# Experts' weights split during the shared units, token counts on TensorE, and the causal mask fused into the row maximum

## What was changed

Seven things are changed together. (1) All eight routed experts' weights are split at units 0, 1, 2, 3, 5, 7, 8 and 9 with four raw buffers in place of two; the remainder of W1 and the rounded part of W2 come from DVE, the remainder of W2 from GpSimd, in part between its indirect transfers. (2) A split's save is issued two routed units later, behind the unit's loads. (3) The token counts over earlier tiles come from 16 more small matmuls that add into the same bank, and DVE's steps of summing go. (4) The choice of experts stands ahead of the shared units, the route matmuls behind the first layer of unit 1, and the places are released in two halves; `x_rows`' second copy is made by a DMA instead of 16 instructions of DVE. (5) `x_sorted` is filled with zeros in 5 long pieces for each partition, and the ids are bounded by a comparison with the experts' last rows instead of being reset in DRAM. (6) The copy of the routed output to SBUF moves from ACT to DVE. (7) A diagonal chunk's mask is added on DVE in the instruction that takes the maximum; its matmul goes.

```diff
@@ -92,9 +92,16 @@
     ROW = P + 1
     NO_TOKEN = 1 << 20
     SLOTS = 4
-    ROUTE_AT = 2
+    ROUTE_AT = 1
+    SHARE_AT = NU - 6
+    RAW = 4
+    FILLS = 5
+    FILL = ROUTED * GQ * ROW // FILLS
     RETURN_AT = {4: [0], 6: [1], 8: [2], 10: [3]}
-    EARLY = 3
+    EARLY = 4
+    SPLIT_AT = [0, 1, 2, 3, 5, 7, 8, 9]
+    LOW_AFTER = {6: S + 2, 10: S + 3, 18: S + 4, 28: S + 5}
...
         euler = sb("euler", [P, TILES])
         ident = sb("ident", [P, P])
         ident_b = sb("ident_b", [P, P], BF16)
-        mask_qk = sb("mask_qk", [P, P], BF16)
+        mask_qk = sb("mask_qk", [P, BANK], BF16)
...
@@ -234,14 +244,20 @@
 
         def split_at(e):
 
-            return slots[e] if e < S else split[:, e % 2, :]
+            if e < S or S + 2 <= e < S + 4:
+                return slots[e if e < S else e - S]
+            return split[:, e % 2, :]
+        def split_before(e):
+            return {S + 4: S, S + 5: S + 1, S + 6: S + 4, S + 7: S + 5}.get(e)
 
         def w1_raw(e):
 
-            return w_all[:, 4 + e % 2, :]
+            return w_all[:, e % RAW, :]
 
         def w2_raw(e):
-            return w_all[:, 6 + e % 2, :].rearrange("p (h d) -> p h d", d=P)
+            return w_all[:, RAW + e % RAW, :].rearrange("p (h d) -> p h d", d=P)
...
@@ -313,11 +330,13 @@
 
         def split_after(u):
 
-            if u < 2:
-                return [S + u]
-            if u == 4:
-                return [S + 2]
-            return [u - SHARED + S + EARLY] if SHARED <= u < SHARED + E - EARLY else []
+            return [S + e for e in range(E) if SPLIT_AT[e] == u]
...
@@ -350,15 +370,15 @@
             sp.dma_start(wdown[:], w_kv_down).then_inc(small_loaded, 16)
 
             def load_raw(e):
-                if e >= 2:
-                    sp.wait_ge(w1_lo_ready, e - 2 + 1)
-                    sp.wait_ge(w2_lo_ready, e - 2 + 1)
+                if e >= RAW:
+                    wait_w1_lo(sp, e - RAW)
+                    sp.wait_ge(w2_lo_ready, e - RAW + 1)
                 sp.dma_start(w1_raw(e), sW1[e] if e < S else W1[e - S]).then_inc(w1_loaded[e], 16)
                 src = sW2[e] if e < S else W2[e - S]
                 sp.dma_start(w2_raw(e), src.rearrange("(h p) d -> p h d", p=P)).then_inc(w2_loaded[e], 16)
 
             def save_split(e):
-                sp.wait_ge(w1_lo_ready, e + 1)
+                wait_w1_lo(sp, e)
                 sp.wait_ge(w2_lo_ready, e + 1)
                 sp.dma_start(w_split[e], split_at(e).bitcast(F32)).then_inc(w_saved[e], 16)
 
@@ -372,6 +392,8 @@
                 slot = slot_of(u)
                 if f == 0:
                     sp.wait_ge(w_saved[S + min(i, E - 1)], 16)
+                    if i < 2:
+                        sp.wait_ge(w_saved[S + 2 + i], 16)
...
@@ -388,17 +410,15 @@
                   .then_inc(xs_loaded[i % XS], 16)
 
             def load_units(f):
-                sp.wait_ge(placed, f + 1)
+                sp.wait_ge(placed, 3 * f + 3)
                 sp.wait_ge(x_scattered, 16 * TOP * TILES * (f + 1))
                 if f == 0:
                     sp.wait_ge(b_saved, 16)
                 for i in range(ROUTED):
                     load_unit(f, i)
-                    e = S + EARLY + i
-                    if f == 0 and e < ALL:
+                    e = S + EARLY + i - 2
+                    if f == 0 and i >= 2 and e < ALL:
                         save_split(e)
-                        if e + 2 < ALL:
-                            load_raw(e + 2)
 
             def load_back(f):
                 for i in range(ROUTED - 2, ROUTED):
@@ -410,16 +430,23 @@
                                      y_parts[at:at + BANK, :].rearrange("(a p) c -> p a c", p=P))\
                           .then_inc(y_back_loaded[g], 16)
 
-            for e in range(2):
+            def copy_rows(f):
+                sp.wait_ge(xn_ready, GROUPS * (2 * f + 1))
+                sp.dma_start(x_rows[:, :, 1, 0:P], x_rows[:, :, 0, 0:P]).then_inc(x_rows_ready, 16)
+            for e in range(RAW):
                 load_raw(e)
             sp.wait_ge(consts_ready, 1)
-            sp.dma_start(x_sorted.rearrange("(a p) c -> p a c", p=P),
-                         filling[:].rearrange("p (o c) -> p o c", o=1).broadcast_to([P, ROUTED * GQ, ROW]))\
-              .then_inc(x_filled, 16)
+            sp.dma_start(x_sorted.rearrange("(p a) c -> p (a c)", p=P).rearrange("p (n k) -> p n k", n=FILLS),
+                         xn_flat[:, 0:FILL].rearrange("p (o k) -> p o k", o=1).broadcast_to([P, FILLS, FILL]))              .then_inc(x_filled, 16)
             for e in range(S + EARLY):
                 save_split(e)
-                load_raw(e + 2)
-                if e == 0:
+                if e + RAW < ALL:
+                    load_raw(e + RAW)
+                if e == S - 1:
+                    copy_rows(0)
                     sp.wait_ge(b1T_ready, 1)
                     sp.dma_start(b_cols.rearrange("e p c -> p e c"), biases[:, S:ALL, :]).then_inc(b_saved, 16)
...
                                pattern=[[-1, P]], channel_multiplier=1).then_inc(pool_step, 1)
 
-            pool.affine_select(out=mask_qk[:], in_=mask_qk[:], compare_op=ALU.is_ge, fill=NEG, base=0,
+            pool.affine_select(out=mask_qk[:, BANK - P:BANK], in_=mask_qk[:, BANK - P:BANK], compare_op=ALU.is_ge, fill=NEG, base=0,
                                pattern=[[-1, P]], channel_multiplier=1).then_inc(pool_step, 1)
...
@@ -585,19 +612,30 @@
                 hi, lo, _, _ = parts(split_at(e))
                 pool.tensor_tensor(lo, w1_raw(e), hi.bitcast(F32), ALU.subtract).then_inc(w1_lo_ready, 1)
 
+            def round_w2(e):
+                pool.wait_ge(w2_loaded[e], 16)
+                pool.tensor_copy(parts(split_at(e))[2], w2_raw(e)).then_inc(w2_hi_ready, 1)
             def lo_w2(e):
-                pool.wait_ge(w2_hi_ready, e + 1)
+                if e < S:
+                    pool.wait_ge(w2_hi_ready, e + 1)
+                else:
...
 
             def scatter_x(f):
-                pool.wait_ge(placed, f + 1)
-                pool.wait_ge(x_rows_ready, f + 1)
-                pool.wait_ge(ids_reset if f else x_filled, 16)
                 for k in range(TOP):
+                    pool.wait_ge(placed, 3 * f + 1 + k)
+                    if k == 0 and f == 0:
+                        pool.wait_ge(x_filled, 16)
+                    if k:
+                        pool.wait_ge(x_rows_ready, 16 * (f + 1))
                     for a in range(TILES):
                         pool.indirect_dma_start(x_sorted, bass.IndirectOffsetOnAxis(place_u[:, k, a:a + 1], 0),
                                                 x_rows[:, a, k, :], None).then_inc(x_scattered, 16)
+                        if f == 0 and k * TILES + a + 1 in LOW_AFTER:
+                            lo_w2(LOW_AFTER[k * TILES + a + 1])
 
             def scatter_y(f, i):
...
-            rstd(0)
-            for e in range(S + EARLY):
-                lo_w1(e)
+            rstd(0, 0)
+            lo_w1(0)
+            rstd(0, 1)
+            round_w2(0)
+            rstd(0, 2)
+            lo_w2(0)
+            rstd(0, 3)
+            lo_w1(1)
+            round_w2(1)
+            lo_w2(1)
+            for e in range(S, S + 2):
                 lo_w2(e)
-                if e == 0:
-                    second_choice(0)
             scatter_x(0)
-            for e in range(S + EARLY, ALL):
...
+            second_choice(0)
+            for e in range(S + E - 2, ALL):
                 lo_w2(e)
             for i in range(ROUTED):
                 scatter_y(0, i)
             row_surroundings_A()
-            pool.wait_ge(xs_mm, ROUTED)
-            pool.dma_start(x_sorted[:, P:ROW].rearrange("(a p) c -> p a c", p=P),
-                           filling[:, P:ROW].rearrange("p (o c) -> p o c", o=1).broadcast_to([P, ROUTED * GQ, 1]),
-                           allow_slow_non_contiguous=True).then_inc(ids_reset, 16)
-            rstd(1)
+            for g in range(GROUPS):
+                rstd(1, g)
...
             pair_body(PAIRS - 1, last=True)
-            rstd(2)
+            for g in range(GROUPS):
+                rstd(2, g)
+            scatter_x(1)
             second_choice(1)
-            scatter_x(1)
             for i in range(ROUTED):
...
@@ -704,20 +746,10 @@
                     act.activation(xnT_hi[:, i % GROUPS * BANK:(i % GROUPS + 1) * BANK], bank[4][:], ACT.Copy)\
                        .then_inc(xs_rounded, 1)
...
-                def copy_tokens(i):
-                    n = f * ROUTED + i
-                    act.wait_ge(y_tok_mm, n + 1)
-                    if i >= 2:
-                        act.wait_ge(y_scattered[i % 2], scatters_of(f, i - 2))
-                    act.activation(y_tok[i % 2].rearrange("p a c -> p (a c)"), bank[5][:], ACT.Copy)\
-                       .then_inc(y_tok_copied, 1)
-                for u in range(NU + 2):
+                for u in range(NU):
...
-                        if u >= SHARED:
```

(180 more changed lines are left out.)

37 lines of the change are left out of this document (22 added, 15 removed).

## What the kernel has to compute

```python
x = L0_attn_x                                        # (1, 2048, 128), float32
x = x + 0.5 * ffn(layernorm(x))                       # FFN 0
x = x + attention(layernorm(x))                       # 16 causal heads of 64
x = x + 0.5 * ffn(layernorm(x))                       # FFN 1, same weights

def ffn(xf):                                          # 8 experts, top 2, 2 shared, hidden 512
    sh = gelu(einsum('td,sdh->sth', xf, sW1) + sb1)
    shared = (einsum('sth,shd->std', sh, sW2) + sb2).mean(axis=0)
    gates = xf @ rW + rb
    topk_vals, topk_idx = top_k(gates, 2)
    topk_probs = softmax(topk_vals)
    w = sum(topk_probs[:, :, None] * onehot(topk_idx), axis=1)
    h = gelu(einsum('td,edh->eth', xf, W1) + b1)
    y = einsum('eth,ehd->etd', h, W2) + b2
    return shared + einsum('te,etd->td', w, y)

def attention(x):
    kv = (x @ w_kv_down) @ w_kv_up
    q, k, v = heads(x @ w_q), heads(kv[..., :1024]), heads(kv[..., 1024:])
    att = softmax(where(causal, (q @ k.T) / 8, -inf))
    return (att @ v) @ w_out
```

## Baseline

| what | value |
|---|---|
| time, median of 3 runs | 1640.82 us (1639.85 to 1641.37) |
| time of the profiled execution | 1641.34 us |
| span of the profile | 1639.6 us |
| TensorE busy | 1339.9 us (82%) |
| VectorE busy | 1120.2 us (68%) |
| ScalarE busy | 1038.1 us (63%) |
| GpSimd busy | 433.0 us (26%) |
| 440 to 1410 us: TensorE, VectorE, ScalarE busy | 929.46, 797.77, 729.12 us of 970 |
| 115 to 250 us: TensorE, VectorE, ScalarE, GpSimd busy | 45.68, 31.15, 31.02, 20.51 us of 135 |
| 20 to 40 us: share of the DMA engines, rate | 1.07, 190 GB/s |

### One profiled run, no edit

The page is one execution under the profiler, slowest core; times in us unless marked ns, Lnnn a source line. Parts: engine busy times, 40 slices in busy tenths (PEclk is TensorE's granted clock), DMA queues, the critical chain, the costliest instruction groups (busy, mean ns, idle before and its releaser), DMA issues.

```text
span 1639.6 us, 20855 instructions
## 1 busy us (share of the span) xinstructions
PE 1339.9 (82%) x6368; PEld 931.1 (57%) x6368; DVE 1120.2 (68%) x2195; ACT 1038.1 (63%) x2082; POOL 433.0 (26%) x428
## 2 busy tenths in 40 slices
PE   5913329928999999999999999999999998855992
PEld 4702317715666666666666566566566565644771
DVE  6712124545978979979879779879879877653553
ACT  3712227713887786786886786786786777543771
POOL 3451034554220220320320320320320300161553
PEclk7957669957999999999999999999999999777996
DMA  9423335331110101101101101101101101014553
GB/s 190 165 73 103 109 137 194 127 57 31 35 35 15 38 22 27 39 22 24 42 10 35 43 8 37 44 8 36 43 8 37 38 9 65 1 44 169 187 179 86
DMA packets 84576, 105.42 MB, mean 64 GB/s; under 512 B 24329, under 2 KB 69571, under 8 KB 77026
## 3 DMA queue, kind: packets, MB, share of 16 engines
q1 hardware_dynamic: 78432, 95.59, 21.1%
q0 software_dynamic: 6032, 8.49, 1.7%
HBM read 62.63 MB, written 27.77 MB: 55 GB/s over the span
## 4 chain that ended last, share of the span: by engine, by line
PE 59%; issue 9%; DVE 9%; ACT 7%; DMA 7%; POOL 6%; SPq 2%; POOLq 0%; DVEq 0%; ACTq 0%
PE bank L1451 7%; PE bank L1378 6%; PE bank L1453 6%; PE bank L1452 6%; PE bank L1428 6%; PE bank L1429 6%; POOL x_sorted L599 4%; PE bank L1350 4%; DMA sums<-raw 2%; DMA xnT<-x_sorted 2%; DVE w_hi L1128 2%; PE bank L1275 2%; PE bank L1355 2%; PE bank L1276 2%; PE bank L1277 2%
## 5 line engine op out<-in xcount | busy, mean ns | idle before, releaser
L1128 DVE TENSOR_TENSOR w_hi<-hbuf,w_hi 128x512 fp32r<-128x512 f32 (+3 forms) x640 | 425.5, 665 | 100.6 <-ACT w_hi L795 58.1
L793 ACT ACTIVATE hbuf<-bank 128x512 f32<-128x512 f32 (+3 forms) x640 | 342.7, 535 | 222.3 <-PE bank L1429 107.0
L1064 DVE TENSOR_REDUCE max_part<-bank 128x1 f32<-128x512 f32 (+3 forms) x640 | 379.6, 604 | 63.7 <-PE bank L1381 35.9
L795 ACT ACTIVATE w_hi<-bank 128x512 fp32r<-128x512 f32 (+3 forms) x640 | 340.4, 532 | 0.0
L606 POOL DMA_INDIRECT y_parts<-xn,row_u x120 | 119.2, 994 | 125.4 <-ACT xn L712 93.5
L644 POOL TENSOR_TENSOR k_cross_B<-qk_stage,k_rows_B 64x512 fp32r<-64x512 f32 x32 | 42.0, 1313 | 385.8 <-ACT k_rows_B L744 385.7
L1451 PE MATMUL bank<-w_hi,w_lo 128*65 128x512 f32 (+1 forms) x320 | 128.7, 402 | 14.5 <-DVE w_hi L1128 12.9
L1295 PE MATMUL bank<-ident,xnT 128*128 128x128 f32 x120 | 21.6, 310 | 145.6 <-DMA xnT<-x_sorted 145.6
L1378 PE MATMUL bank<-w_lo,w_hi 65*128 65x512 f32 (+2 forms) x320 | 138.7, 446 | 1.5 <-DVE max_part L1064 0.7
L1428 PE MATMUL bank<-w_hi,w_lo 67*128 67x512 f32 (+1 forms) x320 | 127.2, 398 | 10.4 <-ACT w_hi L795 6.4
L1428 PE MATMUL bank<-q_rows_B,k_rows_B 128*128 128x512 f32 (+1 forms) x320 | 128.4, 401 | 1.6 <-ACT w_hi L795 0.6
(11 more groups left out here) (211 smaller groups left out, 2834.9 us busy)
## 6 DMA issues: line engine op xcount, KB each, us to landing
w_hi<-w_split SPq DMA_DIRECT2D x17, 1024.0 KB, 5.0
w_lo<-w_split SPq DMA_DIRECT2D x15, 1024.0 KB, 5.0
w_split<-split SPq DMA_DIRECT2D x8, 1024.0 KB, 4.9
xnT<-x_sorted SPq DMA_DIRECT2D x30, 258.0 KB, 5.2
qk_stage<-in_L_ffn_W SPq DMA_DIRECT2D x16, 256.0 KB, 5.6
qk_stage<-y_parts SPq DMA_DIRECT2D x16, 256.0 KB, 4.7
xnT_lo<-w_lo SPq DMA_DIRECT2D x8, 512.0 KB, 4.9
xnT_hi<-w_hi SPq DMA_DIRECT2D x8, 512.0 KB, 6.5
```

Source lines behind the costliest of these rows:

```text
L793: act.activation(prob[:, n % 2, 0:width], bank[n % 2][:, 0:width], ACT.Exp, scale=SCALE)
L795: act.activation(prob_hi[:, n % 4, 0:width], bank[n % 2][:, 0:width], ACT.Exp, scale=SCALE)\
L1064: dve.reduce_max(max_part[:, i, part:part + 1], bank[ring[c % len(ring)]][:, 0:width], axis=AX.X)\
L1128: dve.tensor_tensor(prob_lo[:, n % 2, 0:width], prob[:, n % 2, 0:width], prob_hi[:, n % 4, 0:width].bitcast(F32), ALU.subtract).then_inc(p ...
```

## Timing with the edit

Change in run time: -7.1%.

The changed kernel takes 1525.12 us, the median of 4 runs (1524.84 to 1525.76), against 1641.09 us for the kernel before in the same comparison. The ratio is 0.9293, with a 95% interval of 0.9276 to 0.9309: 116 us faster.

What follows compares the result with a forecast made beforehand. The prediction took FFN 0's routed units as bound by a loop between engines and transfers, and TensorE as nearly always busy in attention. It summed 89 + 15 + 12 + 8 = 124 us, or 1517 us, and predicted 1518 us, range 1490 to 1545 us.

Steps and rivals of the forecast that it cites:

- the largest term: FFN 0's routed stage: near 115 us instead of 203.8 us, 89 us less.
- the other three: Earlier first tokens in FFN 0 (15 us) and FFN 1 (12 us), and attention's mask matmuls (8 us).
- The loop in FFN 0's first routed units: FFN 0's routed units: 25.3 us a unit through DVE and POOL's split and SP's queue; its end saves 89 us.
- out of the way: FFN 0's routed units: saves and raw loads no longer impede a unit's loads, part of the 89 us.
- FFN 0's first tokens: FFN 0's scatters begin 15 us sooner: DVE chooses experts earlier and sums no counts, but waits for two POOL splits.
- FFN 1's first tokens: FFN 1, where nothing else is in the way: first tokens come 12 us earlier.
- The mask: Attention: 256 mask matmuls of about 0.07 us hold TensorE 18 us; half is counted as kept, given as 8 us.
- The prediction's way to a slower kernel: Attention bound by DVE, FFN 0's units near 22 us: about 1650 us; chance of slower by over 0.2%: 0.02.

## Afterwards

### Why the prediction was right, and where its steps were not

It forecast 1518 us, faster, in a range of 1490 to 1545 us; measured were 1525.12 us, 116 us less than before. Its sum was 124 us in four terms. It came within 7 us because misses offset each other: the largest term gave 17 us less than forecast, and the other three together gave 45 us where 35 us were forecast.

The main cause of the 116 us is a wait in the queue that issues the transfers: in FFN 0's first five routed units the next unit's loads stood behind a save that waited for late work, 100.7 us in five waits. With only the saves, and the raw loads behind them, moved back by two units, the kernel before took 1567.54 us instead of 1640.97 us, 73 us less.

**The loop in FFN 0's first routed units, forecast 89 us, measured 72 us.** The prediction read that the first five units took 25.3 us each in a loop through the split of weights and SP's queue, that FFN 1's units without splits showed the pace to come, and that the loop would go. That held: the fifteen units went from 193.1 to 121.3 us between first and last turned tokens, 71.4 us of it in the first five. The size was off by 17 us, since the first five come at 11.0 us each, not at FFN 1's 7.3 us. For the most part this is a wait that the sum left out: VectorE waits twice, 9.8 us in all, for the saves of experts 4 and 5, which the change issues behind the loads of units 2 and 3. With these saves ahead of all loads, five units took 43.4 us instead of 55.0 us and the kernel 1514.87 us. The rest, 8.7 us a unit instead of 7.3 us, is open. So the phrase of the prediction that saves are taken "out of the way" of the loads was wrong for these two: the saves themselves were needed soon.

**What in the change broke the loop.** The prediction credited the splits' move under the shared units, first of all. It is enough, but not needed. In the kernel before, SP's queue held the save of expert 3 between the loads of units 0 and 1; the save waited for a split at the end of unit 0's work, so each unit's load began when the unit before was done, five waits of 100.7 us in all. Moving only the queue's order by two units, saves and raw loads, with all splits where they were, gave 1567.54 us against 1640.97 us, 73 us, and left 14.1 us of this wait. Moving the splits and keeping the old order gave 0.9238 of the time before; the change, with both, gives 0.9293. The bound was a position in a queue, not the work of splitting.

**FFN 0's first tokens, forecast 15 us, measured 16.6 us, for the most part for other reasons.** The prediction gave as causes that VectorE chooses experts earlier and sums no counts. The earlier choice gave nothing here: with the choice and the places put back in the changed kernel, the first tokens of FFN 0 were turned at 103.96 us instead of 103.61 us. Yet even there the first places were ready at 46.85 us, and in the kernel before at 61.54 us. The trace of before shows on GpSimd and TensorE what held the shared units up ahead of them:

```profile
35.75 2.90 POOL L581 TENSOR_TENSOR stat<-euler,stat 128x16 f32<-128x16 f32 x1 [8.92 <-DVE stat L974]
38.62 1.26 POOL L586 TENSOR_TENSOR w_lo<-qk_stage,w_lo 128x512 fp32r<-128x512 f32 x1
39.93 0.79 PE L1202 MATMUL bank<-xnT_hi,w_lo 128*128 128x512 f32 x1 [11.84 <-POOL w_lo L586]
```

GpSimd first took a step for the second choice's share (L581), for which it waited 8.92 us for VectorE's choice of experts. Only then came the remainder of shared expert 1's weights, for which TensorE stood still for 11.84 us. The changed kernel issues this step behind the scatters (`second_choice` in the diff), and TensorE has no such wait. VectorE's own steps for the places, sums included, shrank from 7.2 us to 2.3 us ahead of the first release. The same trace shows what held the scatters once the places were there:

```profile
61.36 0.18 DVE L1029 CAST place_u<-place_f 128x32 uint32<-128x32 f32 x1
...
69.58 1.29 POOL L591 TENSOR_TENSOR split<-qk_stage,split 128x512 fp32r<-128x512 f32 x1 [2.77 <-DVE split L1035]
71.06 1.53 POOL L599 DMA_INDIRECT x_sorted<-x_rows,place_u  x1 [0.18 <-issue]
```

GpSimd first had to take the remainder of routed expert 2 (counted from 0), which waited for its split behind unit 4, and the scatters began 9.5 us after the places were ready. In the changed kernel only two routed splits stand ahead, and the scatters start at 46.80 us, 24.3 us sooner. Of this 7.6 us are lost again, with four remainders of 1.3 us and more between the scatters. These parts are read from the traces; no run moved one of them alone.

**FFN 1's first tokens, forecast 12 us, measured 16.3 us.** Here nothing else is in GpSimd's way, and VectorE's order counts: with the choice put back the first scatter came 8.6 us later. Of the other 7.7 us, 4.9 us are VectorE's shorter steps for the places, of which the sums moved to TensorE are a part; this is read from the traces and was not run apart.

**The mask, forecast 8 us, measured 10.7 us alone and 12.4 us in the attention stretch of the whole change.** The forecast priced TensorE's 256 mask matmuls at 0.07 us, 18 us, and kept 8 us of them (half would be 9 us), the rest in hand for a slower VectorE. The reason for that half did not hold: the fused instruction takes 692 ns where the plain maximum takes 685 ns at 512 columns, a second instruction of 138 ns that writes the maximum out runs beside the next maximum, and VectorE was busy for 1120.6 us instead of 1120.2 us. That 10.7 us and not 18 us came is then a matter of TensorE's price: the matmul behind a mask matmul often starts 30 to 40 ns after it, not 70 ns. No run tested this. In the traces the mask alone took 8.7 us off the attention stretch; the 3.7 us up to 12.4 us are open.

**What was given back.** The prediction's way to a slower kernel, a fused maximum over 1 us longer and crowded transfers, did not come up. With the fill of x_sorted put back into pieces of 516 bytes, the rate from 20 to 40 us fell from 308 to 202 GB/s and the time stayed at 1525.60 us.

### What to carry to other kernels

Where units repeat at a pace that no engine's busy time explains, look at the queue that issues the loads, and at what stands ahead of the next load: a store that waits for late work holds loads that need nothing of it. Before moving the work, move the store behind the loads that will be needed; but then ask who waits for the store, as its buffer comes free later by as much. The Trainium skill, page "DMA: Bandwidth & Descriptors", section "Rules for kernel authors", advises to issue a transfer early and to wait for its semaphore late. This case agrees: with the loads of the next units issued ahead of the waiting save, the kernel took 73 us less.

The same holds for an engine's own queue. A short step that waits for another engine can stand ahead of work that a third engine needs: one step on GpSimd stood ahead of a weight's remainder, and TensorE was idle for 11.84 us.

### What was not expected of the hardware

A tensor_tensor_reduce that adds a bf16 mask from SBUF to f32 scores in PSUM, writes them back and takes the maximum needs 289 ns for 128 columns and 692 ns for 512, within 7 ns of the plain maximum from PSUM (283 and 685 ns). The records show it as two instructions, the second of 138 ns for the readout; in VectorE's timeline the next maximum starts together with the readout.

A mask matmul that the records show as 233 ns busy was worth 10.7 us / 256 = 42 ns of the kernel's time (34 ns by the 8.7 us of the attention stretch). The distance to the next matmul's start, often 30 to 40 ns, is nearer to this than the busy time.

With the fill in pieces of 516 bytes the transfer engines show a share of 1.22 and 202 GB/s; in pieces of 6,192 bytes 0.88 and 308 GB/s, in the stretch from 20 to 40 us of two kernels that differ in nothing else.
